# Whole-row scan lines: a scan and depthwise stage with longer DMA runs, an unpadded conv tile and edge matmuls

## The chip, the cores and the metric

The kernel runs on one core of one Trainium2 chip. The metric is device time in microseconds (us), the median of 3 runs. Times inside the kernel come from one profiled execution of it and count from the start of its span.

## The reference, cut to what matters

Four layers run one after the other on x of 16 images, 32 channels, 256 x 256, in float32. Each layer's input is normalised per image and group of two channels, and each output is added to the running x. The change touches the second layer's horizontal half and the third layer:

```python
# layer 1: a recurrence with a clamp in four directions, then a 1x1 mix of the four
out[0] = xT[0]; out[i] = relu(w_seq[i-1] * out[i-1] + xT[i])
ctx = concatenate([lc, rc, uc, dc], axis=1)        # left, right, up, down
out = relu(einsum('bkhw,ck->bchw', ctx, conv_w) + conv_b)
# layer 2: a 3x3 depthwise convolution whose kernels come from the image's own means
hdn = relu(pooled @ w1 + b1)
kernels = (hdn @ w2 + b2).reshape(b, NK, 3, 3)
out = lax.conv_general_dilated(xg, wgt, padding=[(1, 1), (1, 1)], feature_group_count=b * NK, ...)
```

## The kernel before, in words

The program runs stage after stage: a spectral layer, the vertical scans with their half of the mix (result `pb` in memory), then `scan_depthwise_phase` four times, each for a group of four images (`GI = 4`), with small stages for statistics and for the convolution's kernels (`kernels_phase`) between them, then `depthwise_phase` for the last four images and the gate and attention layer. In groups 2 to 4 of `scan_depthwise_phase` the horizontal scans of the current four images (x1 to x2) run beside the depthwise convolution of the four images before (x2 to y). Group 1 has only the scans. The change edits this function, and a few lines of `kernels_phase`.

A group has 32 steps. Step n takes one of four images (n % 4) and one of eight chunks of rows (n // 4). A chunk is 8 rows in each of the image's 4 quarters (64 rows each). Partitions are 4 blocks of 32 channels. In the scan tiles `x_in`, `xn`, `gt`, `S` and `M` block j holds rows 2j and 2j + 1 of the chunk, for all four quarters one after the other in the free dimension (`[P, .., Q, 512]`), so that each transfer of 32 channels moves four runs of 512 floats (2 KB) per channel. `pb_in` gets sixteen runs of 128 floats (512 B) per channel. The conv tile has blocks by quarter, 10 rows of 256 columns in a row pitch of 264 floats (`PITCH`), so that a pad column on each side can be filled with the mean; its loads move rows of 1 KB.

Each engine has its order written out:

- SP (its own DMA queue, q1 in the profile) issues for step n: `load_x(n + 2)`, which waits for the store of x2 four steps back and for `counted`, ScalarE's statistics of that buffer; at every fourth step the gates of the next chunk; `load_rows(n + 1)`, the conv tile, which waits for `conved` of step n, as the tile has one buffer; `load_pb(n + 1)`, which waits for `fwd_mixed` of step n. An instruction that waits holds all behind it, and transfers of the queue run in order.
- POOL (queue q0) stores x2 when the add of a step is done, and the conv result when ScalarE has unloaded it.
- VectorE: two scans forward (L1030, L1034) with a memset and a copy of the first column, the add of the step before (L1041), two scans backward; then `prepare`, which at an image's first and last chunk builds the convolution's diagonals and pads.
- TensorE: `backward(n - 1)` mixes the backward scans (L1103), then the first two of nine taps of the convolution (`EARLY = 2`, L1144), then `turn(n - 1)` (L1129), which brings the rectified mix into the layout that the add needs, then the other seven taps, then `forward(n)` (pb at L1113, the forward scans at L1103). Each tap is 16 matmuls of 32 x 32 with 512 columns.
- ScalarE: `rectify(n - 1)` (L980), `normalise(n + 1)` (L973), `unload(n)` (L998, L1001), which waits for all nine taps, and `count(n - 1)` (L987, L990), the sums over the new x2.

Of the kernel before, what the change touches and what calls it, by code (L numbers as in the profile page):

```python
# [12 lines left out]
P = 128  # L13
C = 32
# [831 lines left out]
EARLY = 2  # L846


def scan_depthwise_phase(nc, top, tag, b0, x1, pb, gates, io, norm, x2, mv2, dw):
# [6 lines left out]
    with Phase(nc) as mem:  # L856
        sb = lambda n, s: mem.enter_context(nc.sbuf_tensor(tag + n, s, F32))
        gt = sb("gate", [P, 2, 2, Q, 512])
        x_in, xn = sb("x_in", [P, 4, Q, 512]), sb("xn", [P, 2, CE])
        pb_in = sb("pb_in", [P, Q * Q, 2 * QR])  # L860
# [22 lines left out]
        rows = lambda v, at, b, k, j: bass.AP(v.tensor, at + b * (C * HW) + (k * RC + 2 * j) * W, [[HW, C], [QR * W, Q], [1, 512]])  # L883
        with nc.Block() as block:
            @block.sync
            def _(sp):
                def load_gates(k):
                    if k >= 2:
                        sp.wait_ge(step, 8 * GI * (k - 1))
                    for d in range(2):  # L890
                        for j in range(Q):
                            sp.dma_start(gt[C * j:C * j + C, k % 2, d, :, :],
                                         bass.AP(gates.tensor, d * HW + (k * RC + 2 * j) * W, [[0, C], [QR * W, Q], [1, 512]])
                                         ).then_inc(gate_full[k % 2], 16)

                def load_x(n):
# [3 lines left out]
                    for j in range(Q):  # L900
                        sp.dma_start(x_in[C * j:C * j + C, n % 4, :, :], rows(x1, 0, image(n), chunk(n), j)).then_inc(x_full[n % 4], 16)

                def load_pb(n):
                    if n >= 1:
                        sp.wait_ge(fwd_mixed, n)
                    for j in range(Q):
                        sp.dma_start(pb_in[C * j:C * j + C, :, :],
                                     bass.AP(pb.tensor, image(n) * (C * HW) + (chunk(n) * RC + 2 * j) * QR,
                                             [[HW, C], [QR * QR, Q * Q], [1, 2 * QR]])).then_inc(pb_full, 16)

                def load_rows(n):
# [3 lines left out]
                    for q in range(Q):  # L915
# [3 lines left out]
                        sp.dma_start(tile[C * q:C * q + C, r0:r1, COL:COL + W], src).then_inc(d_full, 16)  # L919
# [23 lines left out]
            def _(pool):  # L943
                def store_x2(n):
                    pool.wait_ge(added, n + 1)
                    for j in range(Q):
                        pool.dma_start(rows(x2, W, image(n), chunk(n), j), x_in[C * j:C * j + C, n % 4, :, :]).then_inc(x2_out[n % 4], 16)  # L947

                def store_x3(n):
                    pool.wait_ge(evac, n + 1)  # L950
                    for j in range(Q):
                        pool.dma_start(rows(dw["x3"], 0, dw["b0"] + n // ND, n % ND, j), out[C * j:C * j + C, n % 2, :, :]).then_inc(o_out[n % 2], 16)
# [14 lines left out]
            def _(act):  # L967
                def normalise(n):
# [4 lines left out]
                    act.activation(xn[:, n % 2, :], flat(x_in[:, n % 4, :, :]), ACT.Identity,  # L973
# [8 lines left out]
                def count(n):  # L982
# [4 lines left out]
                    act.activation(seen[:, :], flat(x_in[:, n % 4, :, :]), ACT.Identity, bias=neg[:, i:i + 1],  # L987
                                   accum_out=sums[:, i, 0, k:k + 1]).then_inc(summed, 1)
                    act.wait_ge(summed, n + 1)
                    act.activation(seen[:, :], flat(x_in[:, n % 4, :, :]), ACT.Square, bias=neg[:, i:i + 1],  # L990
# [29 lines left out]
            @block.vector  # L1020
            def _(dve):
# [3 lines left out]
                def scans(n, d):  # L1025
                    at = 8 * n + 4 * d
                    g, xs = flat(gt[:, chunk(n) % 2, d, :, :]), xn[:, n % 2, :]
# [10 lines left out]
                def add(n):  # L1038
                    dve.wait_ge(back, n + 1)
                    xs = flat(x_in[:, n % 4, :, :])  # L1040
# [821 lines left out]
```

## Time and profile before

| what | before |
|---|---|
| median of 3 runs | 9743.74 us (9735.96 to 9753.11) |
| the profiled execution's own time | 9720.09 us |
| its span | 9718.4 us |
| TensorE busy, mean granted clock | 7369.5 us (76%), 0.891 |
| VectorE busy | 7586.3 us (78%) |
| ScalarE busy | 3984.0 us (41%) |
| bytes moved, mean rate | 2087.93 MB, 215 GB/s |
| queue q1 (SP) | 1607564 packets, 1534.59 MB |
| queue q0 (POOL) | 182016 packets, 512.34 MB |

```profile
## 2 busy tenths in 40 slices
PE   8868885888888888544577577757779488888887
...
DVE  7647776999999999799688688868852577777773
...
DMA  9769997778788797788799899989979499999998
```

A digit is the busy share of one fortieth of the span (243 us) in tenths, 9 for 90% and more. The four groups of `scan_depthwise_phase` run from 3991 to 7180 us, about the 17th to the 30th digit. PE is TensorE, DVE VectorE, ACT ScalarE, PEld a weight load of TensorE; "SPq" is a transfer issued by SP.

### The profile page before, as it was taken

Reading aid. Unit: us, or ns where it says so; the run is one execution under the profiler, and the core shown is the slowest. Engines: PE = TensorE matmul, PEld = TensorE weight load, DVE = VectorE, ACT = ScalarE, POOL = GpSimd, SP = SyncE. Lnnn points to the kernel's source line nnn. Section 1 sums busy time; section 2 is a strip of 40 time slices with the busy share of each in tenths; the row PEclk is TensorE's granted clock in tenths of the full one; section 3 lists DMA queues with packets and bytes.
Section 4 is the critical chain, followed back from the end, with each engine's and each line's share of the span. In section 5 each row is a group of like instructions: output and inputs, shape, how many; then the busy total and the mean of one; then the engine's idle time right before and its main releaser. Section 6 shows DMA issues by size and latency. Waiting matters only on the chain. (4 is left out here: it accounts for less than half of the span.)

```text
span 9718.4 us, 262885 instructions
## 1 busy us (share of the span) xinstructions
PE 7369.5 (76%) x114118; PEld 3890.5 (40%) x114118; DVE 7586.3 (78%) x6593; ACT 3984.0 (41%) x2886; POOL 1054.0 (11%) x1557
## 2 busy tenths in 40 slices
PE   8868885888888888544577577757779488888887
PEld 4553332333333333111344344434446245555554
DVE  7647776999999999799688688868852577777773
ACT  4410002444444444333345344535432355555553
POOL 0001110000000000010111111111110022222222
PEclk9979997999999999766789799979889799999999
DMA  9769997778788797788799899989979499999998
GB/s 324 244 184 350 349 316 173 224 207 244 221 215 233 213 238 214 177 179 172 169 244 254 185 246 253 248 190 254 248 182 242 87 165 172 167 170 169 170 173 130
DMA packets 1841601, 2087.93 MB, mean 215 GB/s; under 512 B 720966, under 2 KB 1475340, under 8 KB 1816716
## 3 DMA queue, kind: packets, MB, share of 16 engines
q1 hardware_dynamic: 1607564, 1534.59, 66.4%
q0 software_dynamic: 182016, 512.34, 20.7%
q10 hardware_dynamic: 51712, 37.76, 1.3%
q8 instruction: 87, 1.43, 0.1%
q14 instruction: 222, 1.82, 0.1%
HBM read 1390.67 MB, written 693.64 MB: 214 GB/s over the span
## 5 line engine op out<-in xcount | busy, mean ns | idle before, releaser
L1144 PE MATMUL sd_ps_d<-sd_tile,sd_diag 32*32 32x512 f32 x27648 | 1117.0, 662 | 568.6 <-DMA sd_tile<-x 555.6
L700 PE MATMUL ve_ps<-ve_S,held_w_dir 128*128 128x512 f32 x2048 | 1148.7, 644 | 493.5 <-DVE ve_S L686 489.3
L675 DVE TENSOR_TENSOR_SCAN ve_S<-ve_gate,ve_xn 128x1024 f32<-128x1024 f32 x512 | 1145.4, 2279 | 74.2 <-DMA ve_gate<-gates 46.3
L1030 DVE TENSOR_TENSOR_SCAN sd_S<-sd_gate,sd_xn 128x2048 f32<-128x2048 f32 x256 | 1131.5, 4420 | 45.5 <-PE sd_ps L1103 36.4
L681 DVE TENSOR_TENSOR_SCAN ve_M<-ve_gate,ve_S 128x1024 f32<-128x1024 f32 x512 | 1145.4, 2279 | 2.9 <-DVE ve_S L678 2.8
L1034 DVE TENSOR_TENSOR_SCAN sd_M<-sd_gate,sd_S 128x2048 f32<-128x2048 f32 x256 | 1132.7, 4425 | 8.8
L701 PE MATMUL ve_ps<-ve_M,held_w_neg 128*128 128x512 f32 x2048 | 1116.0, 628 | 0.0
L1592 PE MATMUL ga_ps<-ga_rows,ga_w_att 32*32 32x512 f32 x28672 | 1020.5, 616 | 110.1 <-DMA ga_rows<-maps 83.3
L784 ACT ACTIVATE ve_img<-ve_ps 128x1024 f32<-128x1024 f32 x256 | 492.2, 1923 | 1329.0 <-PE ve_ps L701 1329.0
L1144 PEld LDWEIGHTS sd_ps_d<-sd_tile,sd_diag 32*32 32x32 f32 x27648 | 649.5, 108 | 940.7 <-issue 780.8
L700 PEld LDWEIGHTS ve_ps<-ve_S,held_w_dir 128*128 128x128 f32 x2048 | 394.1, 202 | 1113.6 <-issue 609.5
L1592 PEld LDWEIGHTS ga_ps<-ga_rows,ga_w_att 32*32 32x32 f32 x28672 | 572.0, 104 | 476.8 <-issue 292.9
L947 POOL DMA_DIRECT2D x<-sd_x_in x512 | 275.8, 570 | 4481.8 <-DVE sd_x_in L1041 4478.5
L1526 POOL DMA_DIRECT2D y<-ga_o x512 | 448.7, 1247 | 2081.6 <-DVE ga_o L1731 2009.0
L998 ACT ACTIVATE sd_out<-sd_ps_d,shift 128x2048 f32<-128x2048 f32 x96 | 189.0, 1969 | 1117.8 <-PE sd_ps_d L1144 1117.8
L701 PEld LDWEIGHTS ve_ps<-ve_M,held_w_neg 128*128 128x128 f32 x2048 | 414.2, 202 | 537.6 <-issue 537.6
L597 PE MATMUL iv_psI<-iv_fw,iv_Z 128*128 128x512 f32 x1024 | 545.4, 683 | 101.1 <-DVE iv_xin L641 88.5
L1103 PE MATMUL sd_ps<-sd_S,sd_w_pos 32*32 32x512 f32 x8192 | 411.0, 663 | 244.3 <-DVE sd_S L1036 244.2
L795 ACT ACTIVATE ve_xn<-ve_img,ve_coef 128x1024 f32<-128x1024 f32 x256 | 555.0, 2168 | 88.4 <-DMA ve_img<-x 40.7
L1723 DVE TENSOR_REDUCE ga_cmT<-ga_psT 128x16 f32<-128x512 f32 x512 | 329.7, 686 | 328.9 <-PE ga_psT L1559 328.8
L1041 DVE TENSOR_TENSOR sd_x_in<-sd_x_in,sd_ps 128x2048 f32<-128x2048 f32 x128 | 292.4, 2285 | 301.1 <-PE sd_ps L1129 300.9
L1103 PE MATMUL sd_ps<-sd_M,sd_w_neg 32*32 32x512 f32 x8192 | 475.1, 658 | 0.9 <-issue 0.8
(188 smaller groups left out, 10075.8 us busy)
## 6 DMA issues: line engine op xcount, KB each, us to landing
ve_gate<-gates SPq DMA_DIRECT2D x518, 512.0 KB, 5.5
sp_xin<-x SPq DMA_DIRECT2D x128, 1024.0 KB
iv_xin<-x SPq DMA_DIRECT2D x128, 1024.0 KB, 15.5
x<-iv_xin POOLq DMA_DIRECT2D x128, 1024.0 KB, 8.9
ve_img<-x SPq DMA_DIRECT2D x64, 2048.0 KB
pb<-ve_img SPq DMA_DIRECT2D x64, 2048.0 KB
sd_x_in<-x SPq DMA_DIRECT2D x512, 256.0 KB, 8.4
sd_pb_in<-pb SPq DMA_DIRECT2D x512, 256.0 KB
```

The source lines that it names most:

```text
L597: last = nc.tensor.matmul(psI[:, (2 * op) % 4 + h, :, :].rearrange("p o w -> p (o w)"), Z[:, u, op, h * P:(h + 1) * P], fw[:, :, :].rearra ...
L675: dve.tensor_tensor_scan(flat(S[:, d, :], r), flat(gate[d], r), flat(xn, r), 0.0, ALU.mult, ALU.add).then_inc(step, 1)
L681: last = dve.tensor_tensor_scan(flat(M[:, d, :], r), flat(gate[d], r), flat(S[:, d, :], r), 0.0, ALU.mult, ALU.min)
L700: nc.tensor.matmul(out, w_pos[:, first + d, :], S[:, d, e], start=(d == 0 and extra is None), stop=False)
L701: last = nc.tensor.matmul(out, w_neg[:, first + d, :], M[:, d, e], start=False, stop=(d == 1))
L784: act.activation(img[:, u, :, j * LN:(j + 1) * LN].rearrange("p h l -> p l h"), ps[:, j % 4, :, :].rearrange("p k (l r) -> p (k l) r", r=H ...
L795: act.activation(xn[:, k % 2, :].rearrange("p (l r) -> p l r", r=H), img[:, u, :, k * LN:(k + 1) * LN].rearrange("p h l -> p l h"), ACT.Id ...
L1030: dve.tensor_tensor_scan(order(S[:, d, :], d), order(g, d), order(xs, d), 0.0, ALU.mult, ALU.add).then_inc(step, 1)
L1034: dve.tensor_tensor_scan(order(M[:, d, :], d), order(g, d), order(S[:, d, :], d), 0.0, ALU.mult, ALU.min).then_inc(step, 1)
L1103: last = nc.tensor.matmul(ps[C * g:C * g + C, j, :], w[C * j:C * j + C, :], src[C * j:C * j + C, 512 * g:512 * g + 512], start=start, stop ...
L1144: last = nc.tensor.matmul(ps_d[C * j:C * j + C, q, :].rearrange("p (r w) -> p r w", w=W), diag[C * q:C * q + C, tap, :], tile[C * q:C * q ...
L1592: last = nc.tensor.matmul(ps[C * j:C * j + C, q, :].rearrange("p (r w) -> p r w", w=W), w_att[C * q:C * q + C, d, :], rows[C * q:C * q + C ...
```

## The change

The scan tiles are turned over: block g of the partitions now holds quarter g, and the free dimension 8 whole rows (`CE` = 2048 floats), so that a transfer of 32 channels moves one run of 8 KB per channel for x, the gates and the store of x2. `pb_in` gets four runs of 512 floats (2 KB). What was the quarter in a matmul's operand is now the row pair and the other way round; the number and size of these matmuls stay. The conv result `out` keeps its layout (`pairs`). The conv tile loses its pads: rows of 256 floats, ten of them in one piece. The taps left and right of the centre leave out the column that has no neighbour (255 columns of 256), and 16 matmuls of 4 columns behind the first two taps add to the first and last columns what the pads gave: the mean times the sum of the outer kernel columns, which `kernels_phase` now computes. The nine taps get another order (`ORDER`), the centre column first. ScalarE's `count` moves one step back and ahead of `unload`. `depthwise_phase` is not changed.

```diff
+ORDER = ((0, 1), (0, 0), (0, 2), (1, 0), (1, 1), (1, 2), (2, 0), (2, 2), (2, 1))
...
-        gt = sb("gate", [P, 2, 2, Q, 512])
-        x_in, xn = sb("x_in", [P, 4, Q, 512]), sb("xn", [P, 2, CE])
-        pb_in = sb("pb_in", [P, Q * Q, 2 * QR])
+        gt = sb("gate", [P, 2, 2, CE])
+        x_in, xn = sb("x_in", [P, 4, CE]), sb("xn", [P, 2, CE])
+        pb_in = sb("pb_in", [P, Q, RC * QR])
...
-            tile, out = sb("tile", [P, RD + 2, PITCH]), sb("out", [P, 2, Q, 512])
-            diag = sb("diag", [P, TAPS, C])
+            tile, out = sb("tile", [P, RD + 2, W]), sb("out", [P, 2, Q, 512])
+            diag, edge = sb("diag", [P, TAPS, C]), sb("edge", [P, 2, 2])
...
-        rows = lambda v, at, b, k, j: bass.AP(v.tensor, at + b * (C * HW) + (k * RC + 2 * j) * W, [[HW, C], [QR * W, Q], [1, 512]])
+        rows = lambda v, at, b, k, g: bass.AP(v.tensor, at + b * (C * HW) + (g * QR + k * RC) * W, [[HW, C], [1, CE]])
+        pairs = lambda v, b, k, j: bass.AP(v.tensor, b * (C * HW) + (k * RC + 2 * j) * W, [[HW, C], [QR * W, Q], [1, 512]])
...
-                                         bass.AP(gates.tensor, d * HW + (k * RC + 2 * j) * W, [[0, C], [QR * W, Q], [1, 512]])
-                                         ).then_inc(gate_full[k % 2], 16)
+                                         bass.AP(gates.tensor, d * HW + (g * QR + k * RC) * W, [[0, C], [1, CE]])).then_inc(gate_full[k % 2], 16)
...
-                                             [[HW, C], [QR * QR, Q * Q], [1, 2 * QR]])).then_inc(pb_full, 16)
+                                             [[HW, C], [QR * QR, Q], [1, RC * QR]])).then_inc(pb_full, 16)
...
-                        sp.dma_start(tile[C * q:C * q + C, r0:r1, COL:COL + W], src).then_inc(d_full, 16)
+                        sp.dma_start(tile[C * q:C * q + C, r0:r1, :], src).then_inc(d_full, 16)
...
+                    if n >= 2:
+                        count(n - 2)
                     if dw is not None:
                         unload(n)
-                    if n >= 1:
-                        count(n - 1)
                 rectify(STEPS - 1)
+                count(STEPS - 2)
                 count(STEPS - 1)
...
-                        dve.tensor_copy(tile[:, :, COL - 1:COL + W + 1:W + 1], m.unsqueeze(2).to_broadcast([P, RD + 2, 2]))
-                        dve.tensor_copy(tile[0:C, 0, COL:COL + W], m[0:C, :].to_broadcast([C, W])).then_inc(prepared, 1)
+                        dve.tensor_copy(edge[:, :, :], dw["edge"][:, e, 0:3:2].unsqueeze(1).to_broadcast([P, 2, 2]))
+                        dve.tensor_copy(tile[0:C, 0, :], m[0:C, :].to_broadcast([C, W])).then_inc(prepared, 1)
...
-                    for tap in range(t0, t1):
-                        dy, dx = tap // 3, tap % 3
+                    for at in range(t0, t1):
+                        dy, dx = ORDER[at]
+                        c0, c1 = (1 if dx == 0 else 0), (W - 1 if dx == 2 else W)
                         for j in range(Q):
                             for q in range(Q):
                                 row = 2 * j + dy
...
+                                last = nc.tensor.matmul(ps_d[C * j:C * j + C, q, :].rearrange("p (r w) -> p r w", w=W)[:, :, c0:c1],
+                                                        diag[C * q:C * q + C, 3 * dy + dx, :],
+                                                        tile[C * q:C * q + C, row:row + 2, c0 + dx - 1:c1 + dx - 1],
+                                                        start=(at == 0), stop=(at == TAPS - 1), tile_position=(C * q, C * j))
+                    if t0 == 0:
+                        for j in range(Q):
+                            for q in range(Q):
+                                nc.tensor.matmul(ps_d[C * j:C * j + C, q, :].rearrange("p (r w) -> p r w", w=W)[:, :, 0:W:W - 1],
+                                                 eye[C * q:C * q + C, :], edge[C * q:C * q + C, :, :],
+                                                 start=False, stop=False, tile_position=(C * q, C * j))
...
+                ch.then(dve.tensor_reduce(edge, kern.rearrange("p b (y x) -> p b x y", x=3), AX.X, ALU.add))
+                ch.then(dve.tensor_tensor(edge, edge, norm[:, :, 2].unsqueeze(2).to_broadcast([P, NB, 3]), ALU.mult))
```

## Rows read from the trace of the kernel before

**Rows 1.** The add at L1041, one query per group: duration ns, first and last start.
```profile
L1041 DVE TENSOR_TENSOR sd_x_in<-sd_x_in,sd_ps x32: 2278/2279/2287, 4040.6 to 4674.8; 128x2048 f32<-128x2048 f32 x32
L1041 DVE TENSOR_TENSOR sd_x_in<-sd_x_in,sd_ps x32: 2279/2287/2290, 4774.3 to 5510.7; 128x2048 f32<-128x2048 f32 x32
L1041 DVE TENSOR_TENSOR sd_x_in<-sd_x_in,sd_ps x32: 2278/2289/2290, 5614.7 to 6340.9; 128x2048 f32<-128x2048 f32 x32
L1041 DVE TENSOR_TENSOR sd_x_in<-sd_x_in,sd_ps x32: 2279/2289/2293, 6444.5 to 7173.4; 128x2048 f32<-128x2048 f32 x32
```
**Rows 2.** The page's groups: busy us, mean ns; idle just before, releaser.
```profile
L1144 PE MATMUL sd_ps_d<-sd_tile,sd_diag 32*32 32x512 f32 x27648 | 1117.0, 662 | 568.6 <-DMA sd_tile<-x 555.6
...
L1144 PEld LDWEIGHTS sd_ps_d<-sd_tile,sd_diag 32*32 32x32 f32 x27648 | 649.5, 108 | 940.7 <-issue 780.8
...
L1041 DVE TENSOR_TENSOR sd_x_in<-sd_x_in,sd_ps 128x2048 f32<-128x2048 f32 x128 | 292.4, 2285 | 301.1 <-PE sd_ps L1129 300.9
```
**Rows 3.** Timeline of TensorE, start us, length; in brackets idle before and releaser.
```profile
5900.33 3.58 PE L1144 MATMUL sd_ps_d<-sd_tile,sd_diag 32*32 32x512 f32 x64 [12.09 <-DMA sd_tile<-x]
...
5917.55 1.48 PE L1103 MATMUL sd_ps<-sd_M,sd_w_neg 32*32 32x512 f32 x32
...
5921.85 2.29 PE L1144 MATMUL sd_ps_d<-sd_tile,sd_diag 32*32 32x512 f32 x61 [2.83 <-DMA sd_tile<-x]
...
5924.86 7.47 PE L1144 MATMUL sd_ps_d<-sd_tile,sd_diag 32*32 32x512 f32 x215
```
**Rows 4.** Timeline of SP's issues, the step with gates and the next.
```profile
5860.07 1.89 SPq L919 DMA_DIRECT2D sd_tile<-x  x4
...
5868.77 4.17 SPq L901 DMA_DIRECT2D sd_x_in<-x  x4
...
5881.75 7.84 SPq L919 DMA_DIRECT2D sd_tile<-x  x4
...
5912.53 1.93 SPq L919 DMA_DIRECT2D sd_tile<-x  x4
```
**Rows 5.** Timeline of ScalarE, second half of a count and what follows; a later unload.
```profile
5866.25 2.00 ACT L990 ACTIVATE sd_seen<-sd_x_in,sd_neg 128x2048 f32<-128x2048 f32 x1
...
5868.25 1.95 ACT L980 ACTIVATE sd_y<-sd_ps,sd_bias 128x2048 f32<-128x2048 f32 x1
5870.10 2.08 ACT L973 ACTIVATE sd_xn<-sd_x_in,early_norm_h 128x2048 f32<-128x2048 f32 x1
...
5932.71 1.97 ACT L998 ACTIVATE sd_out<-sd_ps_d,shift 128x2048 f32<-128x2048 f32 x1 [8.08 <-PE sd_ps_d L1144]
```
**Rows 6.** Timeline of VectorE, two adds in a row.
```profile
5874.33 2.29 DVE L1041 TENSOR_TENSOR sd_x_in<-sd_x_in,sd_ps 128x2048 f32<-128x2048 f32 x1 [0.97 <-PE sd_ps L1129]
...
5905.11 2.29 DVE L1041 TENSOR_TENSOR sd_x_in<-sd_x_in,sd_ps 128x2048 f32<-128x2048 f32 x1 [10.10 <-PE sd_ps L1129]
```
**Rows 7.** Stretches of one lone load (tile, pb, x, attention's x_in); last number GB/s.
```profile
5862.00:5866.50 4.50, 3.47 (x98) 1.24 (x74) 4.42 (x3) 4.44 (x7) 2.15 (x4) 1.00 1.11 214
5828.00:5830.80 2.80, 2.80 (x107) 2.08 (x99) 2.77 (x3) 0.75 (x1) 0.00 (x0) 1.00 1.25 194
5833.00:5835.50 2.50, 2.50 (x101) 1.83 (x72) 2.50 (x1) 0.00 (x0) 1.54 (x3) 1.00 1.07 218
8509.00:8511.50 2.50, 2.50 (x101) 1.88 (x72) 0.00 (x0) 0.00 (x0) 0.00 (x0) 1.00 0.98 210
```
**Rows 8.** DMA beside stores: 5884.5 to 5887.5 (gates), 5868.4 to 5870.6 (pb).
```profile
DMA packets 497, 1.23 MB, mean 409 GB/s; under 512 B 76, under 2 KB 76, under 8 KB 497
...
q1 hardware_dynamic: 272, 0.50, 43.1%
...
DMA packets 493, 0.88 MB, mean 402 GB/s; under 512 B 49, under 2 KB 310, under 8 KB 493
...
q1 hardware_dynamic: 263, 0.13, 20.1%
```
**Rows 9.** Timeline of VectorE in the kernels stage, one operation of its chain.
```profile
4709.40 0.19 DVE L1196 TENSOR_REDUCE kn_total<-kern 128x4 f32<-128x36 f32 x1
```

More of the change, by code:

```diff
@@ L899, in load_x @@
                         sp.wait_ge(counted, n - 3)
-                    for j in range(Q):
-                        sp.dma_start(x_in[C * j:C * j + C, n % 4, :, :], rows(x1, 0, image(n), chunk(n), j)).then_inc(x_full[n % 4], 16)
+                    for g in range(Q):
+                        sp.dma_start(x_in[C * g:C * g + C, n % 4, :], rows(x1, 0, image(n), chunk(n), g)).then_inc(x_full[n % 4], 16)
                 def load_pb(n):
@@ L905, in load_pb @@
                         sp.wait_ge(fwd_mixed, n)
-                    for j in range(Q):
-                        sp.dma_start(pb_in[C * j:C * j + C, :, :],
-                                     bass.AP(pb.tensor, image(n) * (C * HW) + (chunk(n) * RC + 2 * j) * QR,
-                                             [[HW, C], [QR * QR, Q * Q], [1, 2 * QR]])).then_inc(pb_full, 16)
+                    for g in range(Q):
+                        sp.dma_start(pb_in[C * g:C * g + C, :, :],
+                                     bass.AP(pb.tensor, image(n) * (C * HW) + g * (Q * QR * QR) + chunk(n) * (RC * QR),
+                                             [[HW, C], [QR * QR, Q], [1, RC * QR]])).then_inc(pb_full, 16)
                 def load_rows(n):
@@ L945, in store_x2 @@
                     pool.wait_ge(added, n + 1)
-                    for j in range(Q):
-                        pool.dma_start(rows(x2, W, image(n), chunk(n), j), x_in[C * j:C * j + C, n % 4, :, :]).then_inc(x2_out[n % 4], 16)
+                    for g in range(Q):
+                        pool.dma_start(rows(x2, W, image(n), chunk(n), g), x_in[C * g:C * g + C, n % 4, :]).then_inc(x2_out[n % 4], 16)
                 def store_x3(n):
@@ L1143, in taps @@
                                 row = 2 * j + dy
-                                last = nc.tensor.matmul(ps_d[C * j:C * j + C, q, :].rearrange("p (r w) -> p r w", w=W), diag[C * q:C * q + C, tap, :],
-                                                        tile[C * q:C * q + C, row:row + 2, COL - 1 + dx:COL - 1 + dx + W],
-                                                        start=(tap == 0), stop=(tap == TAPS - 1), tile_position=(C * q, C * j))
+                                last = nc.tensor.matmul(ps_d[C * j:C * j + C, q, :].rearrange("p (r w) -> p r w", w=W)[:, :, c0:c1],
[8 more added lines that the diff above has]
+                                                 start=False, stop=False, tile_position=(C * q, C * j))
                     if t1 == TAPS:
@@ L1150, in _ @@
                 if dw is not None:
-                    taps(0, 0, TAPS, True)
+                    taps(0, 0, EARLY, True)
+                    taps(0, EARLY, TAPS, True)
                 forward(0, True)
@@ L1162, in _, with kernels_phase @@
                 turn(STEPS - 1)
-def kernels_phase(nc, top, tag, NB, mv, norm, io, kern, shift, shift_near):
+def kernels_phase(nc, top, tag, NB, mv, norm, io, kern, shift, shift_near, edge):
     with Phase(nc) as mem:
@@ L1786, in program @@
             shift, shift_near = (dyn.enter_context(nc.sbuf_tensor(n, [P, NB], F32)) for n in ("shift", "shift_near"))
+            edge = dyn.enter_context(nc.sbuf_tensor("edge", [P, NB, 3], F32))
             part = lambda b: slice(b, b + GI)
@@ L1791, in program @@
                     p = part(b - GI)
-                    before = {"b0": b - GI, "kern": kern[:, p, :], "shift": shift[:, p], "shift_near": shift_near[:, p],
+                    before = {"b0": b - GI, "kern": kern[:, p, :], "shift": shift[:, p], "shift_near": shift_near[:, p], "edge": edge[:, p, :],
                               "mean": norm2[:, p, 2], "x3": y, "mv3": mv3[:, p, :]}
```

22 lines of the change are left out of this document (11 added, 11 removed).

## The prediction

> **What bounds the kernel now.** I read the page's 40 slices first: from the 21st to the 29th VectorE's digit is 6 or 8, while the DMA digit stands at 8 or 9. Those slices hold three of the four scan groups that the change edits, so I then took the starts of one instruction that runs once per step, the VectorE add at L1041. Group 1, which has no depthwise work beside it, takes (4674.8 − 4040.6)/31 = 20.46 us per step [rows 1]; four scans and an add leave VectorE no gap, so this is its floor. Groups 2 to 4 take 736.4, 726.2 and 728.9 us for 31 intervals, 2191.5 us for 93, where the floor would be 1902.8 [rows 1]. The excess is 289 us, and the page's group for the add says what it is: 300.9 us of VectorE idle ahead of it, waiting for the turn at L1129 [rows 2]. That is all that any DMA change here can win in steady state.
>
> Next the timeline, because the sum of waits does not say which wait ends last. TensorE runs in order: backward, two taps, turn, seven taps, forward. The turn stands behind the first taps, and these wait for the tile load (12.09 us in one step, 2.83 us in the next) [rows 3]. The tile has one buffer, so its load is asked for when the previous step's taps are done (SP L919 at 5912.53) and the taps start at 5921.85: 9.32 us [rows 3, 4]. The taps then last until ScalarE's unload starts at 5932.71, 10.86 us later [rows 3, 5]. Load plus taps is a loop of 20.18 us, only 0.3 us under VectorE's floor. So whatever delays the tile load shows at once.
>
> Two things do. Every fourth step the next gates (2.1 MB) go into SP's queue between x and the tile: x asked for at 5868.77, tile at 5881.75, taps at 5900.33, and the add comes 30.78 us after the one before, 10.10 us of it idle [rows 3, 4, 6]. Six such steps in each group of intervals: 18. If each costs 10.3 us like this one, they hold 186 of the 289 us, and the other 75 steps hold 103 us, 1.4 us each: a mean of 21.8 us. In those the loads lose to the stores. Alone, loads of 32 channels run at 214 GB/s in 1 KB packets, 194 in 512 B and 218 in 2 KB [rows 7]. Beside POOL's stores the engines move 402 to 409 GB/s together, but the loads' part (queue q1) depends on their packets: 0.50 of 1.23 MB in 3.0 us with 2 KB, 0.13 of 0.88 MB in 2.2 us with 512 B, which is 167 and 59 GB/s [rows 8].
>
> **The change part by part.**
> *Packets.* x and gates go from 2 KB runs to 8 KB, pb from 512 B to 2 KB, the tile (rows now as long as their pitch) from 1 KB to one run of 10 KB per channel if the ten rows are joined. Bytes, number of transfers and 32 partitions per transfer stay. Loading alone gains almost nothing: the attention stage already loads 32 channels of 8 KB and gets 210 GB/s [rows 7]. The gain is beside stores. If the share follows the packet, as the two rows say, 8 KB against the stores' packets keeps at least the 167 GB/s of 2 KB, and probably the lone 212.
>
> The trace's 210 to 218 GB/s for 32 partitions at any size from 1 KB up [rows 7] meets a rule of the Trainium skill, SBUF — State Buffer, section on the DMA port swizzle: 32 partitions reach 8 of 16 ports, some 218 GB/s at best. By that rule longer runs leave a lone load where it is, and the trace agrees; by the rule and by the rows alike the terms below stand at 212 GB/s.
>
> *Other 75 steps.* pb, x and tile are 3.41 MB, 16.1 us at 212 GB/s, under a step of 20.46. What pushes them past it now is the shared time: two stores of 1.05 MB, some 4.3 us each at the 0.73 MB per 3 us that [rows 8] leave them, in which a load of small packets loses 45 to 150 GB/s, up to 6 us a step. With shares kept, the loop is 9.32 + 10.86 plus the edge matmuls. These are 16 matmuls, 32 records (the page counts two records each: 27648 for 96 steps of 144) [rows 2], ahead of the turn. No row shows a 32x32 matmul of 4 columns. Below, by columns, they cost about zero; 215 records in 7.47 us of which the last lasts 0.59 us make 32 ns each and 1.0 us; above, 108 ns of weight load each, unhidden, 3.5 us [rows 2, 3]. The weight loads hide under the taps now, so I stay between the first two: 0.5 us. The loop becomes 20.7 us against 21.8: 75 × 1.1 = 82 us less. That TensorE gains instead is excluded, because nothing is taken from TensorE but 2 of 512 columns in six of nine taps.
>
> *The 18 gate steps.* ScalarE's count moves from behind the unload to behind normalise, and SP's x load waits for it. Count from the tile request T. Now the count ends about 5868.25, T + 8.2, and x is asked for at T + 8.7 [rows 4, 5]. Afterwards ScalarE waits first for the backward mix, which ends T + 6.5 in the next step (5917.55 + 1.48 against 5912.53) [rows 3, 4], then 1.95 rectify, 2.08 normalise and twice 2.0 and 0.2 for the count [rows 5]: x is asked for at T + 15, its first packet flows at about T + 16, and the queue, done with tile and pb by T + 12 to 14, idles 2 to 4 us. Behind x on SP stand gates, tile and pb. Then x, gates and tile, 4.46 MB at 212 GB/s, 21.0 us, end at T + 37 and the taps start 1.4 us later, T + 38.4; now they start at 5900.33, T + 40.3 [rows 3, 4]. With the edges 0.5 that is 1.4 us less; since pb still meets a store I take 1.0 us: 18 us less. In the other steps the late x (5 us long) ends at T + 21, just as the next tile is asked for, so it costs nothing there while the edges are small.
>
> *The rest.* Group 1 has no waits to lose: zero. At a group's start pb and tile save about 1 us, 3 us in three groups. The kernels stage gets two more chained VectorE operations of about 0.2 us, four times: 2 us more [rows 9]. The copy that pads the tile's columns goes and an edge copy comes, both once per image between VectorE's scans: zero. Unload no longer has the count behind it, so rectify starts up to 1.6 us sooner; the turn is behind the tile anyway, so nothing.
>
> Sum: −82 − 18 − 3 + 2 = −101 us. The profiled execution took 9720.09 us (span 9718.4 and 1.7 around it), 0.24% under the median of 9743.74; the same −1.04% on the median is 9643, and I say **9645 us**, for itself 9590 to 9690.
>
> **Rivals.**
> *Size brings nothing (15%).* What if the shares are set by turns of the two queues and not by packet? Then no wait shrinks, the edges cost 0.5 us in 75 steps (38 us), and the late x costs about 1.5 us in each gate step (27): 9809 us. For it speaks only that the two shared stretches hold different loads; against it that 59 and 167 GB/s lie a factor of 2.8 apart beside the same stores. The Trainium skill, DMA: Bandwidth & Descriptors, section Specifications, puts line rate from 512 B up; by that rule this is the case that comes, and the lone rates (194 to 218) agree with it while the shared ones do not.
> *Dear edges: slower (10%).* The edge matmuls sit ahead of the turn, and also the taps now write 255 columns from an odd one. Each us past 0.5 costs 93 us, so beyond 1.6 us per step the change loses; at the upper bound of 3.5 us about 9900, at 2.3 us 9810. Against it: 32 ns per record now.
> *The tile isn't joined (10%).* If the ten rows stay 1 KB runs, the tile still loses to stores. The other steps keep 21.8 plus 0.5 (38 us more), gate steps save 1.4 us through x and gates (25 less): about 9755.
> *Loads lose their cap (10%).* If longer runs let the engines spread over more partitions and loads alone run at some 350 GB/s, the excess in the other steps goes, and a gate step's x, gates and tile take 13 us instead of 21: some 7 us less in each, 75 × 1.35 + 126 = 227, with 15 us per start: about 9470. Against it stands the 8 KB row at 210.
>
> **How the numbers follow.** Forecast 55%, rivals 15, 10, 10, 10. The range, 9565 to 9795, takes in the forecast's own, the middle case and part of both sides. About 0.2% (19.5 us) is what a measurement here tells from no change. Faster: nearly all of the forecast, the lifted cap, a little of the unjoined tile: 0.67. Within 0.2%: most of the unjoined tile and crumbs, 0.12. Slower: 0.21.
>
> **What would show it.** After: group 1 at 20.46 us per step, still; other steps of groups 2 to 4 near 20.7 and gate steps near 30; VectorE's idle ahead of the add down from 301 to about 200 us, nearly all in gate steps; loads alone still 205 to 220 GB/s, but over 167 beside stores; x asked for 15 us after the tile; edge records adding some 0.5 us between the first taps and the turn. Gate steps of 25 us or other steps of 22 and more would prove me wrong.

## The result, and the profile after

The changed kernel takes 9696.44 us, the median of 5 runs (9675.85 to 9705.58), against 9743.74 (9735.13 to 9753.11) for the kernel before: a ratio of 0.9958, 95% interval 0.9945 to 0.9970. It is faster by 0.42%, 47 us, where 99 were forecast. The sign was right, and the time is inside the range; more than half of the gain did not come. Between the two profiled executions the difference is smaller, 23.6 us of span (9718.4 to 9694.8), because the profile of before lies 24 us under its median.

The add of VectorE (now L1043), one query for each of the four scan groups, answers to [rows 1]:

```profile
L1043 DVE TENSOR_TENSOR sd_x_in<-sd_x_in,sd_ps x32: 2278/2279/2289, 4038.3 to 4673.0; 128x2048 f32<-128x2048 f32 x32
L1043 DVE TENSOR_TENSOR sd_x_in<-sd_x_in,sd_ps x32: 2276/2287/2289, 4777.7 to 5497.4; 128x2048 f32<-128x2048 f32 x32
L1043 DVE TENSOR_TENSOR sd_x_in<-sd_x_in,sd_ps x32: 2279/2287/2290, 5602.4 to 6324.0; 128x2048 f32<-128x2048 f32 x32
L1043 DVE TENSOR_TENSOR sd_x_in<-sd_x_in,sd_ps x32: 2279/2289/2289, 6422.8 to 7141.7; 128x2048 f32<-128x2048 f32 x32
```

Group 1 still takes (4673.0 − 4038.3)/31 = 20.47 us per step. Groups 2 to 4 take 719.7, 721.6 and 718.9 us, 2160.2 in all, only 31.3 less than before.

The page's groups and its line of DMA packets answer to [rows 2]:

```profile
DMA packets 1445059, 2087.96 MB, mean 215 GB/s; under 512 B 720966, under 2 KB 1091084, under 8 KB 1366924
...
L1147 PE MATMUL sd_ps_d<-sd_tile,sd_diag 32*32 32x510 f32 (+1 forms) x27648 | 1077.2, 656 | 512.3 <-DMA sd_tile<-x 491.8
...
L1043 DVE TENSOR_TENSOR sd_x_in<-sd_x_in,sd_ps 128x2048 f32<-128x2048 f32 x128 | 292.4, 2285 | 257.9 <-PE sd_ps L1131 257.8
```

The same bytes move in 1,445,059 packets instead of 1,841,601, so the long runs did arrive. VectorE's idle ahead of the add falls from 300.9 us to 257.8, where some 200 were forecast, and TensorE still waits 491.8 us for the tile (555.6 before).

Split by kind of step, from the starts of the 32 adds of groups 2 to 4 (18 intervals with gates, the first interval of each of three groups, 72 others), it is:

| mean interval, us | before | after | forecast |
|---|---|---|---|
| 18 gate steps | 31.02 | 30.17 | 30.0 |
| 72 others | 21.69 | 21.28 | 20.7 |
| 3 first intervals | 23.7 | 28.3 | 22.7 |

The gate steps came out as worked. The miss is in the others, 0.58 us too long 72 times (42 us), and in the first intervals, 5.6 us three times (17 us). Between groups 1.2 us are lost, and behind the last add 8.1, a stretch that lies anywhere from 2525.0 to 2566.3 us in the kernels below.

Two ordinary steps show where the time stands. SP's issues, answering to [rows 4] (start, length, queue, line):

```profile
5805.54 1.97 SPq L920 DMA_DIRECT2D sd_tile<-x  x4
5808.71 4.21 SPq L908 DMA_DIRECT2D sd_pb_in<-pb  x4
5820.29 1.71 SPq L902 DMA_DIRECT2D sd_x_in<-x  x4
5825.54 3.13 SPq L920 DMA_DIRECT2D sd_tile<-x  x4
...
5841.29 1.71 SPq L902 DMA_DIRECT2D sd_x_in<-x  x4
5848.60 1.96 SPq L920 DMA_DIRECT2D sd_tile<-x  x4
```

TensorE in the same steps, answering to [rows 3]:

```profile
5814.40 2.28 PE L1147 MATMUL sd_ps_d<-sd_tile,sd_diag 32*32 32x512 f32 x61 [2.28 <-DMA sd_tile<-x]
...
5816.29 0.68 PE L1154 MATMUL sd_ps_d<-sd_edge,sd_eye 32*32 32x4 f32 x31
...
5836.07 3.20 PE L1147 MATMUL sd_ps_d<-sd_tile,sd_diag 32*32 32x512 f32 x64 [3.26 <-DMA sd_tile<-x]
5838.51 1.04 PE L1154 MATMUL sd_ps_d<-sd_edge,sd_eye 32*32 32x4 f32 x32
```

The tile asked for at 5805.54 has the queue to itself: taps 8.86 us later, next tile asked for 11.14 us after that, a loop of 20.0 us. x is asked for at 5820.29, T + 14.75, as the prediction said. Its first packet flows at 5821.24 and its last lands at 5827.56, 6.3 us instead of the 5 assumed, and it has then passed T + 21 (T is the tile's request). The next tile, asked for at 5825.54, gets its first packet only at 5827.62, 2.08 us after the request (0.94 in the step before): its taps start 10.53 us after the request, and this tile is asked for 23.06 us before the next one.

Only 1.67 us of the 3.06 us between these two loops are waiting for the load. The other 1.39 are the taps themselves, 12.53 us instead of 11.14 from the first tap to the next request: TensorE had stood idle for 3.26 us, and behind the first of the taps its granted clock falls to one half, 1.2 GHz instead of 2.4. From 5841 it is full again. A row gives start:end, length, TensorE's busy time (records), mean granted clock as a share of full speed, DMA share and GB/s:

```profile
5814.40:5825.54 11.14, 11.14 (x375) 1.00 0.75 218
5836.07:5848.60 12.53, 12.53 (x375) 0.86 0.81 219
...
5838.00:5839.00 1.00, 1.00 (x34) 0.50 0.98 199
5839.00:5840.00 1.00, 1.00 (x61) 0.50 0.59 119
...
5841.00:5842.00 1.00, 1.00 (x37) 1.00 0.03 8
```

This is no single case. In 63 ordinary steps (steps 2 to 29 of groups 2 to 4, less those whose tile stands behind gates), the two parts of the loop are:

| mean, us | request to first tap | first tap to unload | steps with the taps at full clock |
|---|---|---|---|
| before | 9.91 | 11.89 | 23 of 63 |
| after | 9.43 | 12.04 | 29 of 63 |
| after, old count (experiment 1) | 9.13 | 11.55 | 47 of 63 |

At full clock the taps take 10.85 us before and 11.15 after; with a lower mean clock they take 12.1 us or more in every one of these steps. The loop thus has two parts that a change can move, the wait for the load and the clock of the taps.

Why this x takes longer is in the DMA view of two stretches, the lone tile (5806.6 to 5811.5) and the end of x (5824.5 to 5827.5); the columns of a queue are packets, MB and the share of 16 engines:

```profile
DMA packets 159, 1.15 MB, mean 234 GB/s; under 512 B 47, under 2 KB 47, under 8 KB 47
...
q1 hardware_dynamic: 159, 1.15, 101.6%
...
DMA packets 190, 1.02 MB, mean 341 GB/s; under 512 B 65, under 2 KB 65, under 8 KB 65
...
q0 software_dynamic: 126, 0.74, 67.3%
q1 hardware_dynamic: 64, 0.29, 27.6%
```

x asked for that late meets POOL's store of x2, which the change gave 8 KB packets too: in its last 3 us the store moves 0.74 MB and the load 0.29. The step shown is a bad one. Over 42 steps in which neither gates follow x nor the tile came late, x lasts 5.0 to 6.7 us, 5.6 on the mean, and ends at T + 21.4; it lasts 5.8 where over 0.3 MB of the store fall into it (26 steps) and 5.2 elsewhere.

### The profile page after: what moved, and what is told of

Its sections match the earlier page's. It is cut to its first block and busy times, and to the rows that moved or that the text cites. A ratio compares the mean times of both kernels' runs of the same rounds, so it can differ in the third digit from the quotient of the medians.

```text
span 9694.8 us, 269037 instructions
## 1 busy us (share of the span) xinstructions
PE 7406.0 (76%) x117190; PEld 3844.0 (40%) x117190; DVE 7587.4 (78%) x6601; ACT 3990.7 (41%) x2886; POOL 1031.1 (11%) x1557
## 2 busy tenths in 40 slices
DMA packets 1445059, 2087.96 MB, mean 215 GB/s; under 512 B 720966, under 2 KB 1091084, under 8 KB 1366924
## 3 DMA queue, kind: packets, MB, share of 16 engines
q0 software_dynamic: 165632, 512.34, 20.6%
## 5 line engine op out<-in xcount | busy, mean ns | idle before, releaser
L1147 PE MATMUL sd_ps_d<-sd_tile,sd_diag 32*32 32x510 f32 (+1 forms) x27648 | 1077.2, 656 | 512.3 <-DMA sd_tile<-x 491.8
L1147 PEld LDWEIGHTS sd_ps_d<-sd_tile,sd_diag 32*32 32x32 f32 x27648 | 567.9, 107 | 954.1 <-issue 768.2
L948 POOL DMA_DIRECT2D x<-sd_x_in x512 | 252.1, 507 | 4443.5 <-DVE sd_x_in L1043 4442.7
L1105 PE MATMUL sd_ps<-sd_S,sd_w_pos 32*32 32x512 f32 x8192 | 436.2, 701 | 223.2 <-DVE sd_S L1038 221.5
L981 ACT ACTIVATE sd_y<-sd_ps,sd_bias 128x2048 f32<-128x2048 f32 x128 | 251.8, 1967 | 650.1 <-PE sd_ps L1105 650.1
L1043 DVE TENSOR_TENSOR sd_x_in<-sd_x_in,sd_ps 128x2048 f32<-128x2048 f32 x128 | 292.4, 2285 | 257.9 <-PE sd_ps L1131 257.8
```

Of the source, the lines that this page charges most:

```text
L1147: last = nc.tensor.matmul(ps_d[C * j:C * j + C, q, :].rearrange("p (r w) -> p r w", w=W)[:, :, c0:c1], diag[C * q:C * q + C, 3 * dy + dx, ...
```

## The experiments

Theory 1, after the result: the loads gained what was forecast, and the moved count took it back, because a late x stands ahead of the tile in the load queue in every step. Rivals: the edge matmuls or pb are dearer than forecast; the count delays ScalarE's unload; the joined tile or the longer lines bring less. Each table row below is a kernel of its own; the ratio is to runs of the kernel before on the same chip, since its median moved between 9701 and 9744 us, and differences in us between two kernels measured beside different runs carry that too; gates, others and first are mean intervals as above. In the two kernels with x last and nothing else, the gates asked for in step 0 delay the add that ends the first interval, where they otherwise delay the one that begins it, so "first" then holds a seventh gate step. In the two kernels with gates over 4 steps, "gates" are the 21 steps whose scan waits for them.

| kernel | us | ratio (95%) | gates | others | first |
|---|---|---|---|---|---|
| after | 9696 | 0.9958 (0.9945–0.9970) | 30.17 | 21.28 | 28.3 |
| after, old count | 9587 | 0.9849 (0.9832–0.9865) | 26.62 | 20.77 | 27.7 |
| before, count moved | 9773 | 1.0038 (1.0023–1.0052) | 32.17 | 21.95 | 25.5 |
| after, no edges | 9670 | 0.9935 (0.9919–0.9952) | 29.99 | 21.19 | 26.6 |
| lines only | 9647 | 0.9906 (0.9886–0.9925) | 29.73 | 21.10 | 28.8 |
| tile only | 9671 | 0.9945 (0.9928–0.9961) | 30.92 | 20.95 | 26.3 |
| old count, edges twice | 9591 | 0.9864 (0.9848–0.9881) | 26.57 | 20.79 | 22.8 |
| after, x last | 9567 | 0.9835 (0.9819–0.9852) | 26.07 | 20.79 | 30.3 |
| before, x last | 9694 | 0.9993 (0.9984–1.0003) | 31.88 | 21.36 | 30.4 |
| old count, gates spread | 9532 | 0.9801 (0.9785–0.9818) | 21.43 (all steps) | | 26.5 |
| x last, gates over 4 steps | 9845 | 1.0161 (1.0144–1.0178) | 37.06 | 20.62 | 28.4 |
| the same, old count | 9879 | 1.0191 (1.0174–1.0208) | 37.89 | 20.72 | 28.8 |
| x last, gates over 3 steps | 9533 | 0.9795 (0.9770–0.9820) | 21.4 (all steps) | | 27.5 |

**1. The count put back.**

```
                     if 1 <= n and n + 1 < STEPS:
                         normalise(n + 1)
-                    if n >= 2:
-                        count(n - 2)
                     if dw is not None:
                         unload(n)
+                    if n >= 1:
+                        count(n - 1)
```

> The changed kernel, with ScalarE's counting put back behind the unload, as it stands in the kernel before. Theory 1 (the late x is what failed): the x of a step is then asked for some 9 us after the tile instead of 15, it flows while the tile is convolved, and the next tile no longer stands behind it; the other 72 steps fall from 21.3 to 20.5 to 20.8 us, the 18 gate steps from 30.2 to 27 to 29, and the time to 9,590 to 9,650 us. Rival (the edge matmuls or the slow pb cost it): the other steps stay at 21.2 or above and the time within 15 us of the changed kernel's 9,696.

9586.89 us, ratio 0.9849: theory 1, 3 us beyond its range, and 110 us under the changed kernel (1.1% by the ratios). The others fall to 20.77 us, which is the forecast's 20.7, and the gate steps to 26.62, under what theory 1 gave them. From the page (TensorE's wait for the tile, VectorE's idle ahead of the add):

```profile
L1146 PE MATMUL sd_ps_d<-sd_tile,sd_diag 32*32 32x510 f32 (+1 forms) x27648 | 1044.6, 635 | 381.6 <-DMA sd_tile<-x 356.0
...
L1042 DVE TENSOR_TENSOR sd_x_in<-sd_x_in,sd_ps 128x2048 f32<-128x2048 f32 x128 | 292.1, 2282 | 153.7 <-PE sd_ps L1130 153.7
```

The wait for the tile is 136 us shorter than in the changed kernel, and VectorE's idle 104 us; the time follows. By the table of loop parts, an ordinary step gains 0.30 us in the wait and 0.49 in the taps, as more of these run at full clock.

**2. The count moved in the kernel before.**

```
+                    if n >= 2:
+                        count(n - 2)
                     if dw is not None:
                         unload(n)
-                    if n >= 1:
-                        count(n - 1)
```

> The kernel before with only ScalarE's counting moved. Theory 1: x is asked for later, and the tile behind it in every step: the other steps rise from 21.7 to 21.9 to 22.3 us, the gate steps may fall by up to 1 us, the time is 9,745 to 9,790 us. Rival (the move is hidden but in the gate steps, as predicted): other steps as before, gate steps 1 us shorter, 9,720 to 9,735 us.

9773.27 us, ratio 1.0038: slower, in the range of theory 1, and VectorE's idle row says the same:

```profile
L1042 DVE TENSOR_TENSOR sd_x_in<-sd_x_in,sd_ps 128x2048 f32<-128x2048 f32 x128 | 292.6, 2286 | 339.8 <-PE sd_ps L1130 339.8
```

But one part of theory 1 fell here too: the gate steps rose by 1.15 us, where up to 1 us less was held possible. And group 1, which has no tile, rose from 20.46 to 20.87 us per step, so there the move costs in another way (VectorE waits 12.1 us for TensorE's mix). The move costs more in the changed kernel (9696.44 over 9586.89, +1.1%) than here (+0.38%); that fast loads leave the queue idle until x is asked for would explain it, but is argued, not tested.

**3. No edges.** The 16 edge matmuls of a step are left out.

```
-                    if t0 == 0:
-                        for j in range(Q):
-                            for q in range(Q):
-                                nc.tensor.matmul(ps_d[C * j:C * j + C, q, :].rearrange("p (r w) -> p r w", w=W)[:, :, 0:W:W - 1],
-                                                 eye[C * q:C * q + C, :], edge[C * q:C * q + C, :, :],
-                                                 start=False, stop=False, tile_position=(C * q, C * j))
```

> The changed kernel without its 16 edge matmuls (the outer columns lack what lies past the picture). If an edge pass costs the 0.5 us that was forecast and TensorE with the tile's load sets the steps: 0.5 us x 90 steps = 45 us less, 9,650 us. If it costs the 0.75 to 1.04 us that its records span: 9,605 to 9,630 us. If it is hidden behind a late x: within 10 us of 9,696. If edges are what failed in the forecast alone, the other steps fall to 20.7 us.

9670.13 us, 26 us less (0.23% or 22 us by the ratios, whose intervals touch), between the outcomes named. The other steps stay at 21.19, so the edges are not what failed. 26 us over 93 intervals are 0.28 us each. The loop agrees: at full clock it is 11.15 us from the first tap to ScalarE's unload with the edges and 10.81 here. The records span 0.68 us, and 1.04 in the step with the lower clock, but most of it lies under the matmuls on either side.

**4 and 5. Lines alone, tile alone.** In the first, the padded tile (`PITCH`, `COL`), the old tap order and the old count stay, and x, gates, pb and x2 move in whole rows. In the second it is the other way round: `tile` without pads, new tap order and edges, old lines and old count. Of each the lines that decide, against the kernel before:

```
-        x_in, xn = sb("x_in", [P, 4, Q, 512]), sb("xn", [P, 2, CE])
-        pb_in = sb("pb_in", [P, Q * Q, 2 * QR])
+        x_in, xn = sb("x_in", [P, 4, CE]), sb("xn", [P, 2, CE])
+        pb_in = sb("pb_in", [P, Q, RC * QR])
```

```
-            tile, out = sb("tile", [P, RD + 2, PITCH]), sb("out", [P, 2, Q, 512])
+            tile, out = sb("tile", [P, RD + 2, W]), sb("out", [P, 2, Q, 512])
```

> Only the lines of 8 whole rows (x, gates, pb and the store of x2 with their longer packets); padded tile, tap order, no edge matmuls and ScalarE's order as in the kernel before. Theory 1: this holds most of the gain, other steps at 20.5 to 20.9 us, gate steps at 27 to 29, 9,590 to 9,650 us. Rival (the joined tile is what gave the gain that was seen): 9,710 to 9,745 us, near the kernel before.

> Only the unpadded, joined tile with its tap order and edge matmuls; lines, pb, gates and ScalarE's order as in the kernel before. From the first experiment less the lines alone (9,587 - 9,647 = -60 us): 9,660 to 9,690 us if the two parts add up. Rival (a joined tile needs the longer lines beside it to gain): 9,720 to 9,760 us, edges paid and no gain.

9647.07 us (−0.94%) and 9671.11 us (−0.55%). The two make −1.49%, and both together, experiment 1, −1.51%: they add up, within about 0.2% on each, and each is worth its share without the other. The lines alone did not bring "most" of the gain in the sense of their numbers (21.10 and 29.73 us instead of 20.5 to 20.9 and 27 to 29), and one place where the rest shows is the tile in 1 KB packets: 9.47 us from its request to the taps on the mean of ordinary steps, 9.13 with the joined tile of experiment 1.

**6. Edges twice.** Experiment 1 with two rounds over the edge matmuls:

```
                     if t0 == 0:
-                        for j in range(Q):
+                        for j in [0, 1, 2, 3] * 2:
                             for q in range(Q):
```

> The kernel of the first experiment (the changed kernel with ScalarE's counting where it was before) with each of the 16 edge matmuls issued twice, so that the outer columns get their padding twice. Its fellow took 9,587 us with other steps of 20.77 us. If an edge pass costs TensorE the 0.5 us of the forecast and half of it shows: 9,600 to 9,635 us. If it costs 1 us and all of it shows: 9,670 to 9,690 us. If it is hidden beside VectorE's floor: within 10 us of 9,587.

9591.36 us, 4 us from experiment 1, or 0.15% (15 us) by the ratios, whose intervals overlap: nearest the outcome "hidden". The steps say so more firmly, 20.79 us against 20.77. TensorE's taps do grow, at full clock from 11.15 to 11.42 us, but with the tile on time the loop has room for it.

**7. x behind the tile.** The changed kernel, count moved, with SP's order turned:

```
                 for n in range(STEPS):
-                    if n + 2 < STEPS:
-                        load_x(n + 2)
-                    if n % GI == 0 and n // GI + 1 < NK:
-                        load_gates(n // GI + 1)
                     if dw is not None and n + 1 < STEPS:
                         load_rows(n + 1)
                     if n + 1 < STEPS:
                         load_pb(n + 1)
+                    if n + 2 < STEPS:
+                        load_x(n + 2)
+                    if n % GI == 0 and n // GI + 1 < NK:
+                        load_gates(n // GI + 1)
```

> The changed kernel (ScalarE's counting moved, x asked for late) with SP's order in a step turned to tile, pb, x, gates. Theory 1 (what the late x costs is that the next tile stands behind it in the queue): x no longer stands ahead of the tile, other steps fall from 21.3 to 20.6 to 20.9 us, gate steps to 26 to 30, 9,590 to 9,650 us. Rival (the counting itself delays ScalarE's unload, and with it the next taps): other steps stay at 21.2 us, 9,680 to 9,710 us.

9567.32 us, ratio 0.9835, 23 us under the low end: theory 1 holds and the rival falls, since the count stands where the change put it. The edit moves the gates behind the tile too; the other steps, from 21.28 to 20.79 us, speak of x alone. SP's queue, TensorE with what ended its idle, and the page's group for the taps:

```profile
5787.86 2.29 SPq L920 DMA_DIRECT2D sd_tile<-x  x4
5791.03 1.75 SPq L908 DMA_DIRECT2D sd_pb_in<-pb  x4
5792.88 1.77 SPq L902 DMA_DIRECT2D sd_x_in<-x  x4
5808.09 2.76 SPq L920 DMA_DIRECT2D sd_tile<-x  x4
```

```profile
5796.94 2.29 PE L1147 MATMUL sd_ps_d<-sd_tile,sd_diag 32*32 32x512 f32 x61 [1.73 <-ACT sd_ps_d L1002]
...
L1147 PE MATMUL sd_ps_d<-sd_tile,sd_diag 32*32 32x510 f32 (+1 forms) x27648 | 1046.1, 638 | 352.3 <-DMA sd_tile<-x 323.7
```

There are two things to see. x is asked for 5.0 us after the tile and stands behind it, and the queue has finished it by 5805.32, ahead of the next request at 5808.09. And the taps of this step wait last for ScalarE's square (L1002), which must be done with the PSUM tile that they write, not for the load. Most steps still wait for the load (77 of 96, against 5 for the square), but for 323.7 us in all instead of 491.8.

**8. The same order in the kernel before.** The edit of experiment 7, made there alone.

> The kernel before with SP's order alone turned to tile, pb, x, gates. Theory 1 says that x ahead of the tile costs little there, since it is asked for 9 us after the tile and its short packets end before the next one is wanted; the gates no longer stand ahead of a tile by a whole step: other steps 21.2 to 21.7 us, gate steps 29 to 31, 9,670 to 9,730 us. Rival (the order alone would have brought what the whole change was to bring): 9,640 us or less.

9694.29 us, ratio 0.9993 (0.9984 to 1.0003): no change, inside theory 1's range. But its gate steps missed: 31.88 us, where 29 to 31 were expected. Others fall by 0.33 us, gate steps rise by 0.86, and first intervals by 6.7, as each now holds a gate step. So the order pays with the long packets and not with the short ones; that the loads must be quick enough to end inside the step is a reading of this, not tested further.

**9. Gates spread.** Experiment 1 with two of the eight gate transfers issued in each of four steps (`load_gates` takes the list of its parts):

```
-                    if n % GI == 0 and n // GI + 1 < NK:
-                        load_gates(n // GI + 1)
+                    if n // GI + 1 < NK:
+                        load_gates(n // GI + 1, range(2 * (n % GI), 2 * (n % GI) + 2))
```

> The kernel of the first experiment with the 8 gate transfers of a chunk issued two in each of four steps instead of eight in one. Theory 1 (a gate step is the wait of the next tile behind 2.1 MB of gates): the 18 gate steps fall from 26.6 to 20.8 to 22.5 us, the others stay within 0.3 us of 20.77, the first intervals lose some us, 9,470 to 9,520 us. Rival (the queue is full in every step, so gates cost the same wherever they stand): the other steps rise by 1.5 us, 9,560 to 9,590 us.

9531.54 us, 55 us less than experiment 1 and between the two outcomes. The step with gates falls from 26.62 us to the level of all, but all rise to 21.43 on the mean: part of the gates' cost goes and part is spread.

**10 and 11. Both edits.** The edits of experiments 7 and 9 on the changed kernel, count moved; and the same with the count back as in experiment 1.

> The changed kernel (counting moved) with both edits on the queue: SP's order tile, pb, x, gates as in the run of 9,567 us, and two gate transfers in each step as in the run of 9,532 us. If the two add up (gate steps 26.1 to 20.9 us, others at 20.8): 18 x 5.2 = 94 us less than 9,567, 9,460 to 9,485 us. If the load queue is full once every step carries 0.5 MB of gates, as the rise of the other steps to 21.3 us in the spread kernel points to: all steps at 21.2 to 21.6 us, 9,495 to 9,535 us.

> The same kernel with ScalarE's counting back behind the unload. Theory 1 (the place of the count costs only by the queue order it makes; with x behind the tile it is free): within 15 us of the kernel with the counting moved. Rival (the counting itself is worth something on ScalarE): 20 us or more apart.

9845.31 us and 9879.44 us, slower than the kernel before; neither outcome had been thought of. The waits of VectorE in group 2 (us in total, times, longest), and below them the timeline of the last gate issues and of VectorE's scan, name it (all from the first of the two, experiment 10):

```profile
DVE sd_S L1032 <- DMA sd_gate<-gates: 113.4, 7, 17.3
```

```profile
4884.21 0.89 SPq L894 DMA_DIRECT2D sd_gate<-gates  x2
...
4905.37 0.89 SPq L894 DMA_DIRECT2D sd_gate<-gates  x2
...
4919.15 4.42 DVE L1032 TENSOR_TENSOR_SCAN sd_S<-sd_gate,sd_xn 128x2048 f32<-128x2048 f32 x1 [16.67 <-DMA sd_gate<-gates]
```

The last two gate transfers of a chunk now stand behind the tile, pb and x of the step ahead of its first scan: asked for at 4905.37, they hold that scan back by 16.67 us, and another like it seven times a group, in group 1 too, which rises from 20.47 to 22.80 us per step. The edit made a load late that had had three steps to spare. The two kernels lie 34 us apart, so with this stall the rival on the count's place, and not theory 1, got the number; as both wait for gates, that says nothing on the count without it.

**12. Gates over three steps.** Experiment 10 with 3, 3 and 2 transfers in the first three steps of four:

```
-                        load_gates(n // GI + 1, range(2 * (n % GI), 2 * (n % GI) + 2))
+                        load_gates(n // GI + 1, range(3 * (n % GI), min(3 * (n % GI) + 3, 2 * Q)))
```

> The kernel with SP's order tile, pb, x, gates and the counting moved, the 8 gate transfers of a chunk issued 3, 3 and 2 in the first three of its four steps, so that none is left for the last step, where the scan of the next chunk waited 16.7 us for them. If that lateness was all that was wrong with two in each step (its other steps stood at 20.6 us with gates in the queue): every step 20.6 to 21.0 us, 18 x 5.2 = 94 us below the 9,567 us of the run with x last, 9,460 to 9,490 us. If the load queue is too full with 0.8 MB of gates in a step: steps of 21.3 to 22 us, 9,500 to 9,550 us.

9532.75 us, ratio 0.9795: the second outcome. The late gates are gone, yet the steps stand at 21.4 us on the mean (22.4 where the second three go), not 20.8. The 20.6 us of the steps in experiment 10 misled, most likely because the queue caught up during each stall; no run tests that reading. Whether gates are spread with x ahead (experiment 9) or behind, 9532 us is the end of both roads, 2% under the kernel before and 1.6% under the changed one by their ratios.

## Why the prediction was right and where it was wrong

*The step that failed* is in the part on gate steps: "In the other steps the late x (5 us long) ends at T + 21, just as the next tile is asked for, so it costs nothing there". The request at T + 14.75 came as worked; the length did not. x was taken at the lone rate of 212 GB/s, and the store of x2, whose first packet flows 2.5 us after x's own (5823.74), was not laid beside it. In the step shown x lasted 6.3 us and ended at T + 22.0, the next tile was asked for at T + 20.0 and got its first packet 2.08 us later, and a loop of 20.0 us under a floor of 20.46 has 0.46 us of slack. Experiments 1 and 7 show it from both sides: x sooner, or x behind the tile, and the others stand at 20.77 and 20.79 us instead of 21.28. So the prediction priced an edit at zero with a cover that was 0 us wide by its own numbers.

*What the prediction did not have* is TensorE's clock. Its loop takes 10.86 us for the taps, from one step at full clock, and it calls a gain of TensorE "excluded". In the kernel before, 40 of 63 ordinary steps run their taps at a lower clock, and the mean is 11.89 us: the loop's mean of 21.80 us stands 1.62 over the 20.18 of the step that was read, 1.03 of it in the taps and 0.59 in the load (9.91 over 9.32). It is also the larger part of what the late x costs, 0.49 of 0.79 us in each ordinary step against experiment 1. The clock moves with the waits in all these traces, but no run held the one and changed the other, so which share of the gain a shorter wait alone would bring stays open.

*The other 75 steps*, "75 × 1.1 = 82 us less". Without the moved count the others come to 20.77 us against 20.7. That the number came out so well is in part luck: the shares beside stores were to bring all of it, and in experiment 1 the request-to-tap part falls by 0.78 us from the kernel before, while the taps, with the edges added, fall by another 0.34, as more of them run at full clock. With the moved count the others stand at 21.28 in 72 steps, 30 us less instead of 82, and the three first intervals, counted with them, rise by 13.8 us.

*The gate steps*, "18 us less": 18 × 0.85 = 15 measured. Here the move of the count was priced, and the net number held. The prediction did not say how much better these steps are without it: 26.62 us in experiment 1, another 64 us.

*The edges*, 0.5 us a step: about 0.3 measured in the changed kernel, nothing that shows where the tile is on time. The rival of dear edges fell; so did the upper bound of 3.5 us.

*The start of groups*, "3 us less": the wait between groups and the first interval together grow by 15 us. Lines alone and tile alone each show the same 15 us, and the runs with SP's order turned or gates spread in the changed lines stay within 10 us of the kernel before. Without the edges it is 5 us, with the edges twice 17, each from one profile. So the load queue is probably in it, but no run was made to settle what, and it stays open.

*The rivals.* "Size brings nothing" fell with experiments 4 and 5, which gain 0.94% and 0.55% by packets alone. The unjoined tile fell by the packet count. "Loads lose their cap" fell: the lone tile runs at 234 GB/s in the stretch above, not at 350. The step of the forecast there, lone loads at 205 to 220, missed by little; the Trainium skill, SBUF — State Buffer, section on the DMA port swizzle, which the prediction weighed, puts 32 partitions at some 218, and where the stretch reads 234 the measurement decides.

*The shares beside stores.* That a load's part follows its packet is borne out: pb in 2 KB packets beside the store of x3 moves 0.48 MB while the store moves 0.74, in the DMA view of 5813.2 to 5816.2, where pb in 512 B had 0.13 of 0.88 [rows 8]:

```profile
DMA packets 486, 1.22 MB, mean 406 GB/s; under 512 B 71, under 2 KB 71, under 8 KB 486
...
q0 software_dynamic: 229, 0.74, 60.8%
q1 hardware_dynamic: 257, 0.48, 41.6%
```

257 packets of the load stand beside 229 of the store (71 of the two are short ones). The Trainium skill, DMA: Bandwidth & Descriptors, section Queues, rings and completion order, says that each DMA engine takes turns between its queues packet by packet, a packet there being several descriptors. By that rule a store with longer packets takes a larger part, and the 8 KB packets of the x2 store may have taken part of x's gain; no run tried that store in shorter ones. The near-equal counts at unequal bytes agree with such turns; whether the trace's packets are the page's, no run here shows. At the end of x above the counts are 64 and 126 with 8 KB in both, so not equal: x was running out there.

## What to carry to other kernels

In an in-order queue, a load that is not urgent must not be asked for just ahead of one that is: place it right behind the urgent one, or ask for it early, and look at which wait ends last before moving any instruction that a load waits for. An edit priced at nothing because it ends "just as" the next thing starts has no cover; lay every other transfer of that moment beside it, since a store there lengthens it. Spread a rare large load over several steps, but count back from its first reader to the last step in which it may still be asked for. And read the parts of a loop over many steps, with the granted clock beside them: one step at full clock hid 1.0 us of the loop here.

## What the runs showed that was not expected

The place of one short piece of ScalarE's work is worth 1.1% of the whole kernel, 110 us, though ScalarE is busy for 41% of the span: it sets when a load is asked for, and with that how long TensorE waits. Turning SP's order is worth 1.2% with long packets (ratios of 0.9958 and 0.9835) and nothing with short ones (0.9993). And steps of 20.6 us beside a long stall were no evidence that the queue had room: without the stall they came to 21.4.
